# First chunk normalised on VectorE, an early power on GpSimd, reordered loads and memsets, 18 dummies

**Trace summary.** One profiled execution on the slowest core, in us unless ns is written; L12 is line 12 of the kernel. 1 busy time (PEld: TensorE's weight loads), 2 busy tenths in 40 slices (PEclk: granted clock), 3 DMA queues, 4 the chain that ended last, 5 costly groups with the idle time before them and its releaser, 6 DMA issues.

```text
span 874.4 us, 18165 instructions
## 1 busy us (share of the span) xinstructions
PE 853.6 (98%) x7068; PEld 380.3 (43%) x7068; DVE 766.7 (88%) x967; ACT 648.0 (74%) x1251; POOL 245.8 (28%) x562
## 2 busy tenths in 40 slices
PE   6999988999999999999999999999999999999997
PEld 4666644433333333333333333333333333334655
DVE  3777778899999999999999999999999999932775
ACT  3656530588888888888888888888888888887442
POOL 6233221022222222333222222223332233323420
PEclk9999985799999999999999999999999999999999
DMA  3224220000001100000000011100000000000011
GB/s 107 66 81 129 92 98 21 25 28 27 28 27 33 36 31 31 28 26 28 27 27 28 27 34 35 33 30 27 26 28 27 27 27 28 2 3 1 25 36 37
DMA packets 31913, 32.28 MB, mean 37 GB/s; under 512 B 11544, under 2 KB 24664, under 8 KB 31832
## 3 DMA queue, kind: packets, MB, share of 16 engines
q1 hardware_dynamic: 31144, 30.59, 11.5%
q10 hardware_dynamic: 688, 0.59, 0.2%
HBM read 21.73 MB, written 8.39 MB: 34 GB/s over the span
## 4 chain that ended last, share of the span: by engine, by line
PE 95%; DVE 2%; ACT 1%; DMA 0%; POOL 0%; issue 0%; DVEq 0%; ACTq 0%
PE bank L966 38%; PE bank L979 33%; PE wide L871 5%; PE bank L882 5%; PE wide L872 5%; PE wide L931 4%; DVE m_neg L752 1%; PE bank L907 1%; PE bank L896 1%; PE bank L897 1%; PE bank L899 1%; PE bank L860 1%; PE bank L889 1%; DMA x_n<-x 0%; ACT xn_hat L528 0%; PE bank L908 0%
## 5 line engine op out<-in xcount | busy, mean ns | idle before, releaser
L606 ACT ACTIVATE probs<-bank 128x512 f32<-128x512 f32 x1024 | 551.6, 596 | 117.2 <-PE bank L966 66.5
L752 DVE TENSOR_REDUCE m_neg<-wide 128x1 f32<-128x1024 f32 x512 | 611.7, 1216 | 14.4 <-PE wide L931 13.1
L931 PE MATMUL wide<-k_op,q_op 60*128 60x512 f32 x1024 | 386.1, 461 | 5.4 <-DVE m_neg L752 5.4
L966 PE MATMUL bank<-q_op,k_op 64*128 64x512 f32 x1024 | 378.0, 451 | 0.0
L979 PE MATMUL bank<-probs,v 128*32 128x256 f32 x4096 | 321.7, 392 | 0.1
L966 PEld LDWEIGHTS bank<-q_op,k_op 64*128 64x128 f32 x1024 | 156.3, 185 | 214.2 <-ACT probs L606 185.5
L931 PEld LDWEIGHTS wide<-k_op,q_op 60*128 60x128 f32 x1024 | 157.6, 190 | 24.4 <-DVE m_neg L752 21.8
L979 PEld LDWEIGHTS bank<-probs,v 128*32 128x32 f32 x4096 | 84.3, 108 | 171.2 <-ACT probs L606 132.5
L460 POOL TENSOR_TENSOR r_sum<-o_s,neg 128x16 f32<-128x16 f32 x32 | 93.3, 2915 | 23.3 <-DVE o_s L778 23.3
L452 POOL COPY v<-v_all 128x72 f32<-128x72 f32 x32 | 8.0, 250 | 257.1 <-PE bank L979 257.1
L669 DVE SCALAR_TENSOR_TENSOR gated<-th,wide 128x512 f32<-128x512 f32 x48 | 32.6, 680 | 46.0 <-ACT th L554 45.5
(11 more groups left out here) (86 smaller groups left out, 401.0 us busy)
## 6 DMA issues: line engine op xcount, KB each, us to landing
q_op<-q_spill SPq DMA_DIRECT2D x64, 128.0 KB
k_op<-k_spill SPq DMA_DIRECT2D x128, 64.0 KB
q_spill<-q_p SPq DMA_DIRECT2D x8, 512.0 KB, 3.7
q_op<-m_rows SPq DMA_DIRECT2D x248, 4.0 KB
x_n<-x SPq DMA_DIRECT2D x8, 256.0 KB, 2.9
x_r<-x SPq DMA_DIRECT2D x8, 256.0 KB, 3.3
k_spill<-k_p SPq DMA_DIRECT2D x8, 256.0 KB, 4.0
out<-out_c SPq DMA_DIRECT2D x8, 256.0 KB, 2.3
```

Source lines behind the costliest of these rows:

```text
L606: act.activation(probs[:, i % 2, g, 4 * half:4 * half + 4, :].rearrange("p t s -> p (t s)"), t_b[(4 * i + q) % 3][:, :], ACT.Exp, scale=SM ...
L752: dve.tensor_reduce(m_neg[:, par, g, st:st + 1], wide[g][:, :], AX.X, ALU.max, negate=True).then_inc(a_used, 1)
L931: i = mm(wide[g][:, 512 * half:512 * half + 512], q_op[rows, slot, P * st:P * st + P], k_op[rows, slot, 512 * half:512 * half + 512], star ...
L966: mm(t_b[idx % 3][:, :], k_op[rows, u, P * i:P * i + P], q_op[rows, u, 512 * half:512 * half + 512], start=True, stop=True).then_inc(t_rea ...
```

**Starting point.**

| what | value |
|---|---|
| time, median of 3 runs | 874.72 us (873.42 to 876.78) |
| profiled execution: its own time, its span | 876.3 us, 874.4 us |
| PE (TensorE) busy | 853.6 us, 98% of the span |
| DVE (VectorE) busy | 766.7 us, 88% |
| ACT (ScalarE) busy | 648.0 us, 74% |
| POOL (GpSimd) busy | 245.8 us, 28% |
| chain that ended last, by engine | PE 95%, DVE 2%, ACT 1% |
| granted clock of PE, mean of the profiled execution | 0.975 of full speed |
| granted clock in 40 slices of 21.9 us, in tenths | 9999985799, then 9 in every slice |

**Reference program.**

```python
x = x + 0.5 * ffn(layernorm(x), w_gate, w_up, w_down)      # int32 weights / 127, hidden size 384
x = x + attn(layernorm(x), Wq, Wk, Wv, memory, memory_norm, memory_weight)
x = x + 0.5 * ffn(layernorm(x), w_gate, w_up, w_down)
# layernorm: (x - mean) / sqrt(var + 1e-5)
# ffn: (silu(x @ w_gate.T) * (x @ w_up.T)) @ w_down.T
# attn: 16 query heads on 8 key heads of size 8, softmax over 1024 keys,
#       mixed with elu(q) @ memory / (elu(q) @ memory_norm) by sigmoid(memory_weight)
```

**Modification.** The first chunk alone is normalised by VectorE, in one instruction a tile: subtract the mean, multiply by the scale. Its bias is no longer waited for, and ScalarE skips it. VectorE does this before the moments of the second chunk. GpSimd builds the identities first, then calls its power once on constants into a slot that is written again later; the memset of v_all moves behind the scale of the second chunk. The second chunk's rows and the down weights are loaded by the sync engine's queue once the gate and up weights have landed, and the weights are cast in two parts. TensorE runs 18 dummy products instead of 14.

```diff
--- before.py
+++ after.py
@@ -138,9 +138,10 @@
 
 
         xn_in, xr_in = [sem("xn_in0"), sem("xn_in1")], [sem("xr_in0"), sem("xr_in1")]
-        w_loaded = sem("w_loaded")
+        up_loaded, down_loaded = sem("up_loaded"), sem("down_loaded")
         mem_loaded, mw_loaded = sem("mem_loaded"), sem("mw_loaded")
         zeroed, ones_set, ident_set, op_set = sem("zeroed"), sem("ones_set"), sem("ident_set"), sem("op_set")
+        pow_set = sem("pow_set")
         w_cast, mw_exp, mix_step = sem("w_cast"), sem("mw_exp"), sem("mix_step")
 
         class FfnSems:
@@ -294,9 +295,12 @@
                 do(spill, pair, h, -2)
 
             load_n(0, 0)
-            load_n(0, 1)
             sp.dma_start(mw[:, :], bass.AP(memory_weight.tensor, memory_weight.offset, [[0, P], [1, 1]])
                          ).then_inc(mw_loaded, 16)
+            sp.wait_ge(up_loaded, 16 * 2)
+            load_n(0, 1)
+            sp.dma_start(w_int[:, 2, :].rearrange("p (k d) -> p k d", k=KH),
+                         wd_t.rearrange("(k p) d -> p k d", p=P)).then_inc(down_loaded, 16)
             load_r(0, 0)
             sp.dma_start(wq_s[:, :], wq).then_inc(mem_loaded, 16)
             sp.dma_start(wk_s[:, :], wk).then_inc(mem_loaded, 16)
@@ -369,24 +373,28 @@
             def constant_rows():
 
 
+                pool.memset(v_all[:, :, :], 1.0).then_inc(ones_set, 1)
                 pool.memset(q_op[:, :, :].bitcast(f32), 0.0).then_inc(op_set, 1)
                 pool.memset(k_op[:, :, :].bitcast(f32), 1.0).then_inc(op_set, 1)
                 pool.wait_ge(op_set, 2)
 
             for h in range(2):
                 pool.sem_inc(spilled[h], CREDIT)
-            pool.memset(neg_half[:, :], -0.5)
-            pool.memset(neg_one[:, :], -1.0)
-            pool.memset(neg_16[:, :, :], -1.0)
-            pool.memset(mem_s[:, :], 0.0)
-            pool.memset(norm_s[:, :], 0.0).then_inc(zeroed, 1)
             pool.memset(ident[:, :], 0.0)
             pool.memset(ident_b[:, :], 0.0).then_inc(ident_set, 1)
             pool.wait_ge(ident_set, 1)
             for m in (ident, ident_b):
                 pool.affine_select(out=m[:, :], in_=m[:, :], compare_op=ALU.not_equal, fill=1.0, base=0,
                                    pattern=[[-1, P]], channel_multiplier=1).then_inc(ident_set, 1)
-
+            pool.memset(neg_half[:, :], -0.5)
+            pool.memset(rstd[:, 1, 0, :], 1.0)
+            pool.memset(neg_one[:, :], -1.0)
+            pool.memset(neg_16[:, :, :], -1.0).then_inc(pow_set, 1)
+            pool.wait_ge(pow_set, 1)
+            pool.tensor_tensor(rstd[:, 1, 1, :], rstd[:, 1, 0, :], neg_half[:, :], ALU.pow).then_inc(pow_set, 1)
+            pool.wait_ge(pow_set, 2)
+            pool.memset(mem_s[:, :], 0.0)
+            pool.memset(norm_s[:, :], 0.0).then_inc(zeroed, 1)
             def x1_plus_memory(pair, h):
 
                 wait_alone(pool, am_done, at(2, pair, h + 1))
@@ -425,7 +433,6 @@
                 if isinstance(pair, int) and 2 * pair + h == -1:
                     constant_rows()
 
-            pool.memset(v_all[:, :, :], 1.0).then_inc(ones_set, 1)
             chunk_loop(pool, phase1)
             pool.memset(v9[:, :, :, :], 0.0)
             pool.memset(m_parts[:, :, MUSED, :], 0.0)
@@ -518,9 +525,7 @@
         @block.scalar
         def _(act):
             for n, w in enumerate((wg_t, wu_t)):
-                act.dma_start(w_int[:, n, :], w).then_inc(w_loaded, 16)
-            act.dma_start(w_int[:, 2, :].rearrange("p (k d) -> p k d", k=KH),
-                          wd_t.rearrange("(k p) d -> p k d", p=P)).then_inc(w_loaded, 16)
+                act.dma_start(w_int[:, n, :], w).then_inc(up_loaded, 16)
 
             def normalise(src, dst, rs, ready, tiles=range(TPC)):
 
@@ -531,6 +536,8 @@
                     i.then_inc(ready, 1)
 
             def ffn_normalise(f, pair, h, tiles=range(TPC)):
+                if f is f1 and isinstance(pair, int) and 2 * pair + h == 0:
+                    return
                 act.wait_ge(f.scale, at(2, pair, h + 1))
                 if later(pair, h, 2):
                     act.wait_ge(f.xt_ps, at(2, pair, h - 1))
@@ -741,9 +748,16 @@
 
 
             ffn_moments(f1, 0, 0)
+            dve.wait_ge(up_loaded, 16 * 2)
+            dve.tensor_copy(w_f[:, 0:2, :], w_int[:, 0:2, :]).then_inc(w_cast, 1)
+            dve.wait_ge(f1.root, 2)
+            for m in range(TPC):
+                step = dve.tensor_scalar(x_hat[:, 0, m, :], x_n[:, 0, m, :], mv[:, 0, m, 0:1], rstd[:, 0, 1, m:m + 1],
+                                         ALU.subtract, ALU.mult)
+            step.then_inc(f1.xhat, 1)
             ffn_moments(f1, 0, 1)
-            dve.wait_ge(w_loaded, 16 * 3)
-            dve.tensor_copy(w_f[:, :, :], w_int[:, :, :]).then_inc(w_cast, 1)
+            dve.wait_ge(down_loaded, 16)
+            dve.tensor_copy(w_f[:, 2, :], w_int[:, 2, :]).then_inc(w_cast, 1)
 
             def row_maxima(K, par, st, heads=range(GROUP)):
 
@@ -872,6 +886,8 @@
                 mm(up_b[n % 2][:, :], w_f[:, 1, P * k:P * k + P], x_t[:, h, :], start=True, stop=True).then_inc(f.gu, 1)
 
             def ffn_down(f, pair, h):
+                if f is f1 and isinstance(pair, int) and 2 * pair + h == 0:
+                    pe.wait_ge(w_cast, 2)
                 if later(pair, h, 1):
                     pe.wait_ge(f.res, at(2, pair, h))
                 for blocks in (range(KH - 1), range(KH - 1, KH)):
@@ -916,7 +932,7 @@
                 for _ in range(n):
                     mm(out[:, 0:P], eye[:, :], eye[:, :], start=True, stop=True)
 
-            stay_warm(14, pv_b)
+            stay_warm(18, pv_b)
 
             def max_scores(it, u, J, n, st, q):
```

**Estimate beforehand.** The prediction took a chain of waits to bound the first 12 us, TensorE being full later. 2.1 us from earlier transposes plus 1.4 us from the clock made 3.5 us: 871.2 us, range 867.5 to 874.0 us.

**Effect.** The kernel now needs 0.63% more time.

The kernel became slower: 880.44 us (879.44 to 881.51, 8 runs) against 874.16 us for the kernel before in the same comparison, a ratio of 1.0063 with a 95% interval of 1.0046 to 1.0080. The forecast was 871.2 us.

What follows compares the result with a forecast made beforehand.

Steps and rivals of the forecast that it cites:

- The failed step: Start: GpSimd's large memsets shift late, end near 20 us, when chunk 2's scale is wanted, with slack before TensorE; no cost.
- The gain at the start: Chain of waits before TensorE's first transposes: four pieces removed, transposes about 2.1 us earlier, near 8.0 us.
- the 0.5 us of the forecast: First chunk's load: fewer transfers beside it, so it lands about 0.5 us sooner, an estimate.
- the four moment steps: VectorE normalising the first chunk: cost like its moments, 0.87 us, in place of ScalarE's 1.66 us; about 1.05 us saved.
- 6.2 us at most: TensorE's 18 dummies before the transposes: 6.2 us at most from about 1.8 us, nearly closing the idle time.
- The early power: GpSimd's power for the first chunk: a first call paid early gives back about 0.55 us of 1.60 us.
- The clock: TensorE after the transposes: 3.4 us at granted clock 0.54 fits in about 1.8 us at full clock; some 1.4 us back.
- a gain at the start reaches the end: Whole kernel: TensorE is later busy for a whole stretch, so what the start saves, 3.5 us, should reach the end.
- The other way to a slower end: Low-clock stretch near 109 to 175 us: some 8 us longer at half clock, about 876 us; no chance of its own.

Runs made afterwards that it cites:

- the kernel with the two-source form: The changed kernel with VectorE's sum 1 + e on two columns as a tensor_tensor in place of a tensor_scalar; 879.61 us, ratio 1.0044 to the kernel before.

**Why the prediction was wrong.**

**Main cause of the outcome.** One VectorE instruction of 128 x 2 elements, the tensor_scalar that adds 1 to the mixing weights, took 5.93 us instead of 0.17 us, because it met two GpSimd memsets back to back and was held until the second ended. With this instruction and the reciprocal and the copy that follow it moved behind the memsets, and everything else of the change kept, the kernel took 872.41 us, 0.34% less than before (0.23% to 0.46%); with it in place 880.44 us, 0.63% more than before. With memsets laid across it in the otherwise unchanged kernel before, that kernel took 881.67 us against 875.64 us.

**The failed step.** The prediction said that GpSimd's large memsets shift late and end near 20 us, and that this had slack. The end was right (20.53 us), the slack was not: TensorE idled for 5.63 us. The prediction asked only when GpSimd would be wanted next, not what VectorE would run meanwhile, and put this term at nothing. A memset also keeps some of VectorE's instructions out. Before, the memset of k_op ended 0.09 us after the tiny instruction had started, and next to nothing was lost; the change moved the two in opposite directions, the instruction 2.3 us earlier and the memset 3.5 us later. VectorE's products for TensorE came behind the held instruction in its stream: the next one started at 20.87 us.

**Which instructions are held.** During a memset a tensor_scalar and a copy, both with one source and both ends in SBUF, were held (5.93 us and 5.74 us). A tensor_tensor of two SBUF sources (0.16 us), a reciprocal (0.17 us), the moments (0.86 us) and the products with a PSUM operand (0.69 us) were not. The reciprocal and the moments have one source in SBUF too, so this alone doesn't make an instruction wait. Nor did every tensor_scalar conflict with GpSimd: the four that normalise the first chunk, with a mean and a scale per row, ran at 7.48 us beside a GpSimd product, which took its usual 0.20 us, and the four took 0.34 to 0.35 us each; none of them met a memset. This fits the rule of the Trainium skill, page "SBUF — State Buffer", section "Who interferes with whom": VectorE shares one pair of ports with GpSimd; a copy, cast or tensor_scalar may run in a mode that needs the pair and then blocks against any GpSimd instruction, while a tensor_tensor blocks only against one that reads SBUF, which a memset doesn't. The traces agree with both halves as far as a memset goes; in which mode the held instructions ran they don't show, and no run here tested a tensor_tensor against a GpSimd instruction that reads SBUF.

**The price after the wait.** In the trace the last chunk but one is normalised for its projection at 113.96 us with the held instruction and at 106.13 us with it moved behind the memsets: 7.83 us for an excess of 5.76 us (5.93 - 0.17). After the idle time of 5.63 us TensorE's granted clock was 0.66 from 20 to 30 us, and the next two pairs of products and the block of down products took 2.05 + 1.71 + 3.73 = 7.49 us, against 1.12 + 0.86 + 2.68 = 4.66 us without the wait, at a granted clock of 1.00. That is 2.83 us more. The wait itself delayed the first of these products by 5.01 us (22.42 against 17.41 us), and 5.01 + 2.83 = 7.84 us. It is less than the excess of 5.76 us because without the wait this product is held up by ScalarE's copy of the transposed chunk (to 17.37 us) and VectorE has some 0.75 us to spare.

**The gain at the start: right in kind, too large in size.** The forecast was 2.1 us up to the transposes; it was 1.2 us (8.90 us against 10.11 us). The first chunk landed about 0.3 us sooner; the 0.5 us of the forecast came from no row. VectorE's four steps took 1.12 us, not the 0.87 us of the four moment steps that the estimate was taken from. GpSimd's step before the power took 0.21 us longer. And the 18 dummies took 6.99 us in the profiled execution, not 6.2 us at most: they ran to 9.07 us, past the 8.60 us at which the chunk was ready. With the mixing weights moved the same 18 took 6.03 us, so this varies between executions; why is not shown.

**The early power: right number for the power, wrong reason.** The prediction took the 0.55 us by which the first power (1.60 us) exceeded the second (1.04 us) for the cost of a first call. But the new early call, now the first, took 1.03 us, so there was no first-call cost to save. The timelines point to a conflict between the same two engines, with GpSimd as the one that loses time. Before:

```profile
6.50 1.59 POOL L405 TENSOR_TENSOR rstd<-rstd,neg_half 128x4 f32<-128x4 f32 x1
...
7.33 0.73 DVE L746 CAST w_f<-w_int 128x1152 f32<-128x1152 int32 x1
```

After:

```profile
5.55 0.53 DVE L752 CAST w_f<-w_int 128x768 f32<-128x768 int32 x1
5.72 0.44 POOL L410 TENSOR_SCALAR rstd<-mv 128x4 f32<-128x4 f32 x1 [2.14 <-DVE mv L644]
```

The power ended at 8.09 us, just after VectorE's cast (8.06 us), although it had started 0.83 us before it. After, a shorter cast ran earlier, and it was GpSimd's step before the power that met it: 0.44 us instead of 0.23 us, to 6.16 us, with the cast ending at 6.08 us. So 0.34 us of the 0.55 us were left, and by these rows it was the earlier, shorter cast that freed the power, not the early call. No run took the early call out alone.

**The clock: right in kind, too large in size.** With TensorE's dummy products running up to the transposes the granted clock from 12.6 to 16 us was 1.00 instead of 0.54. ScalarE's first tanh came 2.30 us earlier (12.27 against 14.57 us), 1.26 us of it by the earlier start and 1.04 us by the clock; 1.4 us had been forecast for the clock.

**That a gain at the start reaches the end: right.** With the held instruction moved, the first block of down products started 2.36 us earlier than before (19.40 against 21.76 us), and the last chunk but one was still normalised 2.36 us earlier (106.13 against 108.49 us). The medians differ by 3.2 us, close to the 3.5 us of the forecast's sum, but partly by luck, as the start gave 2.36 us. The profiled executions differ by 5.4 us in their spans (869.0 against 874.4 us): 2.36 us up to 126 us, the other 3.1 us in the stretch of low clock between 126 and 180 us, and nothing after it. The loss of the changed kernel reached this stretch whole, too (5.47 us at 114 us); behind it 4.2 us were left in the profiled executions, and 6.3 us in the medians.

**The other way to a slower end** that the prediction named, a longer stretch of low clock between 109 and 175 us, was not the cause: the 5.47 us were lost before 114 us.

**What to carry to other kernels.**

Before a long GpSimd memset is moved, list what VectorE will run beside it: one copy or tensor_scalar between SBUF tiles, even of 2 or 16 columns, can wait until the memset ends, and for the next one too, with VectorE's stream behind it. A tiny instruction that takes microseconds and ends 0.02 to 0.03 us after a memset of GpSimd is the sign of it in these traces. Changing the form of the held instruction doesn't help while another that can be held stands behind it; move the group, or the memset.

**What was unexpected of the hardware.**

- A waiting VectorE instruction is not sure of its turn when one memset ends and the next begins: across q_op's and k_op's memsets it was passed over three times, in three kernels (5.93, 5.57 and 5.74 us), and let in once (0.72 us). In the recorded rows the second memset starts 0.05 to 0.06 us before the first ends.
- A VectorE product with a PSUM operand that stood right behind a held copy started 0.08 us after it and ended in the same hundredth of a us (20.83 us and 18.81 us, in two kernels), so its own 0.69 us did not come on top of the wait. Behind a held tensor_scalar, whose result the next instruction needed, everything came on top.
- The stretch at low clock after the first stage varies in length. From the normalising of the last chunk but one to the first long group of weighted values it took 52.23 us in the profile before (108.49 to 160.72 us) and 52.35 us after (113.96 to 166.31 us), but 50.13 to 50.18 us in the four other profiles. Three of these four contain the change and one, the kernel before with the long memsets (115.10 to 165.25 us), doesn't, so these 2 us do not go with the change. One profile each; but the ten runs of the kernel with the two-source form alone fall into three of 876.4 to 876.8 us, with a mean granted clock of 0.979, and seven of 879.0 to 880.8 us, with 0.973 to 0.975. What sets the length was not followed.
